# A fused attention and mixture-of-experts kernel: two more blocks of shared units ahead of the experts, fills behind sixteen more dispatches, eight output buffers, early gates

**Profile.** How to read it: one execution, slowest core, us unless ns; L and a number is a source line. 1 busy time by engine, 2 the same in 40 slices (tenths; PEclk the granted TensorE clock), 3 DMA queues, 4 the chain that set the end, 5 groups by cost and what they waited for, 6 DMA issues and landing times.

```text
span 389.3 us, 9803 instructions
## 1 busy us (share of the span) xinstructions
PE 324.1 (83%) x2395; PEld 232.7 (60%) x2396; DVE 259.5 (67%) x982; ACT 216.4 (56%) x553; POOL 195.9 (50%) x239
## 2 busy tenths in 40 slices
PE   0697997868988985356799989999899999997597
PEld 0365755645765754224477656777677777775375
DVE  3477678877787888858845365566566666665774
ACT  0576686656665674244366455566566666663441
POOL 1553342114664675599877015566556656655300
PEclk9987586765565595559899999999999999999699
DMA  8903211212433454332753457987677777789953
GB/s 279 351 5 126 65 64 67 67 65 95 138 127 109 125 154 149 111 137 88 251 201 115 79 99 148 151 163 136 135 165 164 152 148 161 161 210 349 333 169 135
DMA packets 82108, 57.87 MB, mean 149 GB/s; under 512 B 58906, under 2 KB 75549, under 8 KB 82080
## 3 DMA queue, kind: packets, MB, share of 16 engines
q1 hardware_dynamic: 63648, 39.60, 37.9%
q0 software_dynamic: 6912, 17.84, 15.0%
q10 hardware_dynamic: 11520, 0.09, 1.8%
HBM read 24.58 MB, written 24.53 MB: 126 GB/s over the span
## 4 chain that ended last, share of the span: by engine, by line
PE 37%; DVE 9%; issue 6%; DMA 5%; POOL 3%; ACT 2%; SPq 1%; ACTq 0%; POOLq 0%; DVEq 0%
PE bank L738 19%; PE bank L753 12%; DMA ranked<-ctx_all 3%; PE bank L744 1%; PE bank L869 1%; PE bank L745 1%; PE bank L746 1%; DVE x_all L1375 1%; DMA ctx_all<-slot_rows 1%; POOL slot_rows L1449 1%; POOL ranked L1480 1%; DVE hid L1228 1%; DVE w L1030 1%; SPq L431 1%; ACT hh L550 1%
## 5 line engine op out<-in xcount | busy, mean ns | idle before, releaser
L1480 POOL DMA_INDIRECT ranked<-ctx_all x80 | 80.1, 1001 | 71.8 <-ACT ctx_all L592 41.9
L738 PE MATMUL bank<-w,ctx_all 128*128 x480 | 84.7, 313 | 0.9 <-DMA ctx_all<-slot_rows 0.9
L753 PE MATMUL bank<-w,hT 128*128 (+3 forms) x560 | 80.7, 275 | 5.6 <-ACT ctx_all L592 4.4
L1449 POOL DMA_INDIRECT slot_rows<-rows_all,slot_k x64 | 66.2, 1035 | 16.0 <-issue 14.1
L753 PEld LDWEIGHTS bank<-w,hT 128*128 128x128 f16 (+1 forms) x560 | 53.4, 99 | 20.3 <-issue 7.9
L545 ACT ACTIVATE silu<-bank 128x176 f32<-128x176 f32 x112 | 35.4, 316 | 40.5 <-issue 22.1
L550 ACT ACTIVATE hh<-hid 128x176 f16<-128x176 f32 x112 | 39.0, 348 | 32.4 <-DVE hid L1228 29.7
L1232 DVE TENSOR_TENSOR hh<-hid,hh 128x48 f16<-128x48 f32 x112 | 23.4, 209 | 50.1 <-ACT hh L550 48.6
L738 PEld LDWEIGHTS bank<-w,ctx_all 128*128 128x128 f16 x480 | 43.3, 98 | 18.0 <-issue 1.5
L1228 DVE SCALAR_TENSOR_TENSOR hid<-bank,silu 128x176 f32<-128x176 f32 x112 | 37.2, 332 | 10.8 <-ACT silu L545 10.0
L592 ACT ACTIVATE ctx_all<-bank,ctx_all 128x256 f32<-128x256 f32 x80 | 37.5, 469 | 6.4 <-DMA ranked<-ctx_all 5.5
(11 more groups left out here) (146 smaller groups left out, 569.2 us busy)
## 6 DMA issues: line engine op xcount, KB each, us to landing
wst<-w_dram SPq DMA_DIRECT2D x18, 608.0 KB, 4.0
w<-ranked SPq DMA_DIRECT2D x16, 512.0 KB, 9.6
slot_rows<-pad_rows SPq DMA_DIRECT2D x17, 144.0 KB
x_all<-x_dram SPq DMA_DIRECT2D x4, 512.0 KB, 8.9
ctx_all<-ctx_dram SPq DMA_DIRECT2D x1, 1536.0 KB, 11.2
out_dram<-x_all SPq DMA_DIRECT2D x3, 512.0 KB, 2.9
ctx_all<-slot_rows SPq DMA_TRANSPOSE x80
ctx_all<-slot_rows ACTq DMA_DIRECT2D x80, 1.0 KB
```

What stands on the lines that cost most here:

```text
L738: i = mm(U[j][:, 0:UP1], xt(2 * part + k), w[:, span(wcol + wpart * WH + k * UP1, UP1)], start=k == 0 and (wpart, part) == (0, 0), stop=k ...
L753: i = mm(y[:, 0:T], hT[0:rows, j, k * P:(k + 1) * P], w[0:rows, span(col, T)], start=start and n == 0, stop=stop and n == len(parts) - 1)
L1449: G.indirect_dma_start(scatter_rows, bass.IndirectOffsetOnAxis(ap=slot_k[:, b * TOPK + k:b * TOPK + k + 1], axis=0), rows32[:, b * ROW32:( ...
L1480: G.indirect_dma_start(ranked, bass.IndirectOffsetOnAxis(ap=pair(m)[1], axis=0), y_sb[:, m % YR, :], None, bounds_check=(TOPK + 1) * TOKEN ...
```

**Old kernel.**

- time, median of 3 runs: 392.92 us (392.09 to 397.2)
- profiled execution: time; span: 391.28 us; 389.3 us
- mean granted TensorE clock: 0.847 of full speed
- TensorE busy: 324.1 us (83%)
- VectorE, ScalarE, GpSimd busy: 259.5, 216.4, 195.9 us
- DMA moved: 57.87 MB, mean 149 GB/s
- 350 to 360 us: TensorE busy; DMA rate: 7.77 of 10 us; 348 GB/s
- 360 to 370 us: TensorE busy; DMA rate: 5.06 of 10 us; 332 GB/s
- 370 to 380 us: TensorE busy; DMA rate: 9.84 of 10 us; 174 GB/s

**Computes.**

```python
xt = x.reshape(-1, D)                                   # 2048 tokens of 256
scores = softmax(xt @ Wg.T)                             # 16 experts in 4 groups
topi = top_k(mask_to_best_2_groups(scores), 4)          # 4 experts for each token
h = silu(einsum('td,eid->eti', xt, W1)) * einsum('td,eid->eti', xt, W3)     # inner size 176
y = einsum('etd,te->td', einsum('eti,edi->etd', h, W2), combine)
z = silu(xt @ Ws1.T) * (xt @ Ws3.T) @ Ws2.T             # shared part, inner size 2 x 176
out = x + y + z
```

**Modification.** 28 units (B1 = 14 blocks) run ahead of the experts, and 4 in the drain; blocks 12 to 15 (from SUMS = 12 on) still get their tables from TensorE. Fills follow the dispatches of blocks 8 to 15 instead of 8 to 11, each ordered after the one before by a semaphore. There are eight output buffers; each has its own count of stores for which a table's loads wait, where one count, rounded up, held for all four. ScalarE's gates of the drain's first two units run inside the experts' last steps. In the drain VectorE does two adds behind each unit.

```diff
-        YR = 4
+        YR = 8
-        meta = reuse(MR * 2)
+        meta = sb("meta", [P, MR * 2])
-        B1 = 12
+        B1 = 14
+        SUMS = 12
-        SPACED = (8, 12)
+        SPACED = (8, B)
...
-            stored = [sp.value_load(done_i[0:1, k:k + 1], min_val=16, max_val=16 * NT // YR) for k in range(TOPK)]
             for k in range(TOPK):
+                stored = [sp.value_load(done_i[0:1, at:at + 1], min_val=16, max_val=16 * NT // YR) for at in range(k * YR, k * YR + YR)]
                 for m in range(YR):
-                    sp.wait_ge(y_out[m], stored[k])
+                    sp.wait_ge(y_out[YR - 1 - m], stored[m])
...
-                        wait(act, y_out[m], 4 * (t - m))
+                        wait(act, y_out[m], 2 * (t - m))
...
-            expert_pipeline(act, estep, 5)
+            def turn(s, step_v, r):
+                estep(s, step_v, r)
+                if r is None and s in (NT + 1, NT + 2):
+                    n = 2 * B1 + s - NT - 1
+                    gate(SH, n, n % 2, n % 2)
+            expert_pipeline(act, turn, 5)
...
-                b = n // 2 - 1
-                if n % 2 == 1 and b >= B1:
-                    add_tables(b, 0, 1)
-                    for a in range(B1 if b == B1 + 1 else b, b + 1 if b > B1 else b):
-                        add_tables(a, 2)
+                if n == 2 * B1 + 2:
+                    add_tables(SUMS, 0, 1)
+                    add_tables(SUMS + 1, 0, 1)
+                elif n == 2 * B1 + 3:
+                    add_tables(B1, 0, 1)
+                    add_tables(SUMS, 2)
+                    add_tables(SUMS + 1, 2)
+                elif n == 2 * B1 + 5:
+                    add_tables(B1 + 1, 0, 1, 2)
+                    add_tables(B1, 2)
...
             def adds(stage, n):
-                add_part(AHEAD + n - 2 * B1)
+                for i in range(2):
+                    add_part(AHEAD + 2 * (n - 2 * B1) + i)
...
                     if SPACED[0] <= b < SPACED[1]:
-                        wait(pool, spaced, TOPK * (b - SPACED[0]) + k)
+                        pool.wait_ge(spaced, 12 + TOPK * (b - SPACED[0]) + k)
                         G.memset(scratch[:, :], 0.0).then_inc(spaced, 1)
```

More of the change, by code:

```diff
@@ L200, in build @@
         tab_i = sb("tab_i", [1, 3 * NT], I32)
-        done_n = sb("done_n", [1, TOPK], I32)
-        done_s = sb("done_s", [1, TOPK], I32)
-        done_i = sb("done_i", [1, TOPK], I32)
         row_i, pair_i, exp_i = (tab_i[:, n * NT:(n + 1) * NT] for n in range(3))
@@ L210, in build @@
         RING = 4
-        YR = 4
+        YR = 8
         MR = 8
+        done_n = sb("done_n", [1, TOPK * YR], I32)
+        done_s = sb("done_s", [1, TOPK * YR], I32)
+        done_i = sb("done_i", [1, TOPK * YR], I32)
         _at = [0]
@@ L296, in build @@
         STEPS = B + 5
-        B1 = 12
+        B1 = 14
+        SUMS = 12
         POOL_LAG = 11
         PACED = 10
-        SPACED = (8, 12)
+        SPACED = (8, B)
         scratch = sb("scratch", [P, 2 * T])
-        spaced = sem("spaced")
+        spaced = S["r1_eps"]
         AFTER_COUNT = 5
@@ L454, in _ @@
                 sp.wait_ge(y_out[m], 16 * NT // YR)
-            for n in range(B1 // CB):
+            for n in range(SUMS // CB):
                 sp.wait_ge(acc_done, n + 1)
@@ L458, in _ @@
                              x_all[:, CB * n * T:CB * (n + 1) * T].rearrange("p (b t) -> p b t", t=T)).then_inc(S["out_written"], 16)
-            for b in range(B1, B):
-                sp.wait_ge(SH["y_ready"], b + 1)
+            for b in range(SUMS, B):
+                sp.wait_ge(SH["y_ready"], B1 + b - SUMS + 1)
                 sp.dma_start(out[b], x_all[:, span(b * T, T)]).then_inc(S["out_written"], 16)
-            sp.wait_ge(S["out_written"], 16 * (B1 // CB + B - B1))
+            sp.wait_ge(S["out_written"], 16 * (SUMS // CB + B - SUMS))
         @block.scalar
@@ L553, in units @@
                 tail = 1 if first > 0 else 0
-                if shared(n, 0, first, last):
-                    gate(SH, n, n % 2, n % (2 if tail else UF))
+                if shared(n, 0, first, last) and not (tail and n < 2 * first + 2):
+                    gate(SH, n, n % 2, n % 2 if tail else (n - 2 * B1) % UF)
                 if shared(n, T_LAG[tail], first, last):
@@ L598, in estep @@
                     if not isinstance(s, int):
-                        act.wait_ge(y_out[v], 4 * (s - MR - v) + 16)
+                        act.wait_ge(y_out[step_v % MR], 2 * (s - MR - step_v % MR) + 16)
                     load_pair(step_v)
@@ L760, in first_units @@
                     pe.wait_ge(S["wl_ready"], 2)
-                for name in (("thph_ready",), ("g_ready", "p_ready"), ("xt_ready",), ("pt_ready", "gmv_done"))[n] if n < 4 else ():
+                for name in (("xt_ready",), ("thph_ready",), ("g_ready", "p_ready"), ("pt_ready", "gmv_done"))[n] if n < 4 else ():
                     pe.wait_ge(S[name], B)
@@ L764, in first_units @@
                     wait(pe, SH["h_ready"], n - UF + 1)
-                    up(SH["up_mm"], n % UF, lambda k: xT_all[:, span((n // 2 * 4 + k) * P, P)], n % 2 * WU)
+                    up(SH["up_mm"], (n - 2 * B1) % UF, lambda k: xT_all[:, span((n // 2 * 4 + k) * P, P)], n % 2 * WU)
                 if n == 5:
@@ L795, in last_units @@
                     pe.wait_ge(SH["hT_ready"], n - 1)
-                    down(SH["dn_mm"], n % 2, YS[b - 1 - first], n % 2 * WU, start=n % 2 == 0, stop=False)
+                    down(SH["dn_mm"], n % 2, YS[b - 1 - SUMS], n % 2 * WU, start=n % 2 == 0, stop=False)
             def transpose_table():
@@ L866, in add_tables @@
                     if k >= added[0]:
-                        pe.wait_ge(*part_in(B1 // CB, k))
+                        pe.wait_ge(*part_in(SUMS // CB, k))
                         added[0] = k + 1
-                    i = mm(YS[b - B1][:, 0:T], ident, part(b // CB, k)[:, b % CB * T:(b % CB + 1) * T], start=False, stop=k == TOPK - 1)
+                    i = mm(YS[b - SUMS][:, 0:T], ident, part(b // CB, k)[:, b % CB * T:(b % CB + 1) * T],
+                           start=b < B1 and k == 0, stop=k == TOPK - 1)
                 if TOPK - 1 in ks:
@@ L1254, in rank_tiles @@
             def rank_tiles():
-                link(V.tensor_scalar(done_n[:, :], ntc[0:1, NE - TOPK:NE], float(YR - 1), None, ALU.add))
-                link(V.tensor_scalar(done_s[:, :], done_n[:, :], YR.bit_length() - 1, None, ALU.logical_shift_right))
+                tiles = ntc[0:1, NE - TOPK:NE].unsqueeze(2).broadcast_to([1, TOPK, YR])
+                others = c("first", 1)[:, 0:YR].unsqueeze(1).broadcast_to([1, TOPK, YR])
+                link(V.scalar_tensor_tensor(done_n[:, :].rearrange("p (k m) -> p k m", m=YR), tiles, float(P), others, ALU.mult, ALU.add))
+                link(V.tensor_scalar(done_s[:, :], done_n[:, :], (P * YR).bit_length() - 1, None, ALU.logical_shift_right))
                 V.tensor_scalar(done_i[:, :], done_s[:, :], 4, None, ALU.logical_shift_left)
@@ L1336, in first_units @@
                 if shared(n, 0, first, last):
-                    hidden(SH, n, n % 2, n % UF)
+                    hidden(SH, n, n % 2, (n - 2 * B1) % UF)
                 between("S", n)
@@ L1382, in _ @@
             shared_units(dve, last_units, B1, B, 0, adds)
-            for b in range(B1, B):
-                dve.wait_ge(sum_mm, b - B1 + 1)
+            for b in range(SUMS, B):
+                dve.wait_ge(sum_mm, b - SUMS + 1)
                 xs = x_all[:, span(b * T, T)]
-                V.scalar_tensor_tensor(xs, YS[b - B1][:, 0:T], 1 / WS, xs, ALU.mult, ALU.add).then_inc(SH["y_ready"], 1)
+                V.scalar_tensor_tensor(xs, YS[b - SUMS][:, 0:T], 1 / WS, xs, ALU.mult, ALU.add).then_inc(SH["y_ready"], 1)
         @block.gpsimd
```

**Outcome.** The edit cost 0.53% of the run time.

The changed kernel takes 395.0 us in the median (392.45 to 399.16, 34 runs), the kernel before 392.75 in the same comparison. The ratio is 1.0053, 95% interval 1.0032 to 1.0075: slower by half a per cent, about 2 us. Some executions, of either kernel, are slower as a whole, and the ratios leave these out, so a ratio can differ a little from the quotient of two medians. The two profiled executions differ by more (395.46 against 391.28 us, spans 393.6 and 389.3); I use the profiles for where the time lies, and the ratios for how much.

What follows compares the result with a forecast made beforehand. Bounds: experts waiting for all 64 dispatches, VectorE's adds and units in turn, last adds waiting for TensorE. Terms +5.8, -3.9, -1.3, -0.9, -1.5 gave -1.8 us, with slightly more allowed: 390.5 us, range 386 to 395.

Steps and rivals of the forecast that it cites:

- The experts start about 5.8 us later, and TensorE gains nothing from the move: Dispatch stage: fills delay the last dispatch and experts, +5.8 us; four units moved forward keep TensorE busy without gain there.
- Eight buffers shorten the experts' end by 0.9 us: End of the experts: eight output buffers absorb the late stores of the last tiles, estimated at -0.9 us.
- Four turns instead of eight, with early gates and fewer sums, shorten the drain by 6.7 us: Drain: four two-add turns -3.9 us, early gates about -1.3, shorter wait of the last adds about -1.5.
- 3.9 + 1.3: Drain: turns from 17.7 to 13.8 us, -3.9; early gates remove ScalarE's wait after the four first adds, about -1.3.
- The 1.5 us that I took from the last adds' wait for TensorE: Last output adds: of their 2.33 us wait for TensorE, about -1.5 us, since fewer table sums are left.
- The table loads should start slightly earlier relative to the tiles, because each buffer is waited for by its own count.: Table loads after the experts: a slightly earlier start relative to the tiles, no size given; adds cost as before.
- The strongest way to the other side: Drain: last rank's tables land 5.8 us later, VectorE stands before the third unit; about 396 us, no own chance given.
- Slightly more, for TensorE's shorter idle stretches: TensorE: a gain slightly beyond the summed -1.8 us, allowed for shorter idle stretches; no separate size given.

**Why the prediction was wrong.**

The forecast was 390.5 us, about 2 us less than before; the kernel became 0.5% slower (ratio 1.0053, interval 1.0032 to 1.0075), 395.0 us. The main cause is a wait of 5.2 us in the drain, the stretch after the experts in which VectorE adds the stored expert results (a table for each rank of expert) in turn with the last units. VectorE stood in front of the third of the four drain units for the last rank's tables. They came late because SyncE now reads 32 store counts instead of 4, eight ahead of each rank's loads, on top of the experts' later start. The wait holds up TensorE too, because the last rank's adds come in the middle of VectorE's turns. With the reads moved to an earlier idle time of SyncE the wait fell to 0.9 us and the ratio to 0.9995 (0.9955 to 1.0034); with one count per rank to 0.65 us and 0.9978; with the reads left and the last rank's adds put at the end the ratio was 0.995 (0.9912 to 0.9988). One count and the new order together gave 0.9971, so these are two handles on the same wait.

Point by point:

- **The experts start about 5.8 us later, and TensorE gains nothing from the move.** The size held roughly: the third expert tile moved by 6.5 us, from 223.31 to 229.77. The cause I gave, the fills that delay the last dispatch, was not what set it. With the fills taken back the last dispatch went out 4.8 us earlier and the first expert tile only 0.7; four units at TensorE's pace of 1.61 us (6.4 us in all) hold the experts back by themselves.
- **Eight buffers shorten the experts' end by 0.9 us.** TensorE's part was mis-sized: from the third expert tile to the last expert result it took 4.1 us less (134.4 against 138.6), and 3.3 less with the buffers alone. But the drain begins with VectorE's first add, which in the kernel before came at 358.51, ahead of TensorE's last wait. With the buffers alone it came 1.0 us sooner, counted from the third expert tile, and the time did not change measurably (0.9989, interval 0.9961 to 1.0017). For what starts the drain the sum came out close by luck: VectorE's first add came 4.7 us later, and 5.8 - 0.9 is 4.9, but the start was 6.5 us later and the gain 1.8.
- **Four turns instead of eight, with early gates and fewer sums, shorten the drain by 6.7 us.** This term of the sum holds only where the tables are there. From the first add to the end of the span the kernel before took 30.8 us, so the forecast was 24.1. With one count for each rank and the last rank's adds at the end it was 24.3, with the reads moved 25.2; in the changed kernel it was 30.4. That 24.3 meets 24.1 is partly luck. From the end of the four first adds to the end of the turns the kernel before took 19.7 us, the one with 24.3 us 13.4: 6.3 us less, where I had 3.9 + 1.3 = 5.2, mostly as the eight turns were 18.5 us and not 17.7. The 1.5 us that I took from the last adds' wait for TensorE did not come: that wait was 2.33 us before, 2.03 in the changed kernel and 2.29 in the one whose drain took 24.3.
- **"The table loads should start slightly earlier relative to the tiles, because each buffer is waited for by its own count."** This is the step that failed. I looked at what the count waits for and not at what it costs to have it. The loads were hardly held by stores, but by SyncE's program order: in both kernels they follow SyncE's last transpose and the reads behind it, by 2.6 us before the change and 5.1 us after it. The first one moved by 10.3 us, from 344.07 to 354.38, while VectorE's first add moved by 4.7; 7.8 of the 10.3 us are the later last transpose (341.45 and 349.26), 2.5 the reads. Ahead of the last rank the next eight reads held its first load from 370.45 to 375.12.
- **The strongest way to the other side** was named: the last rank's tables late, VectorE needing them after the second unit and standing before the third, about 396 us. That is what happened, at 395.0, but I had its lateness from the dispatches alone and gave it too little weight. Without the added reads the experts' later start leaves a wait of only 0.65 to 0.88 us; with them it is 5.2.
- **"Slightly more, for TensorE's shorter idle stretches"** did not come either: TensorE stood idle for 4.73 us behind the first adds (3.78 before) and for 4.13 us behind the wait for the table.

What stays open: the profile of the kernel with the reads moved has a drain 5.2 us shorter, and the medians fell by 2.3. In that execution the drain also began 1.8 us later, after an expert stage that was 1.6 us longer beside earlier table loads, so its span is 3.5 us shorter; the rest is within what single executions differ by. That the earlier loads made the expert stage longer isn't shown. Whether the fills cost anything at all wasn't settled (ratio with the old fills 1.0002, 0.9962 to 1.0043).

**What to carry to other kernels.**

Before a stage with several producers is shortened, list for each input when it is needed and when it comes, in the new order: here the work was taken out as planned, and a table that used to come in time became the bound. A finer wait condition has a price on the engine that must read it; read such values while that engine is idle, not between the transfers that they guard. And put the adds that need the latest input last, so that the wait for it doesn't hold up an engine that others wait for.

**What the hardware showed that I had not expected.**

- A read of one value into a SyncE register takes about 0.55 us: in the chain of waits of the kernel with the old fills, reads start at 368.42, 368.99 and 369.54. Eight of them and their waits held the next load back by 4.7 us (368.42 to 373.08).
- GpSimd's last indirect stores took twice as long as the others (1.9 to 2.0 us instead of 0.98). Why isn't shown: in the kernel before, three stores with 0.31 to 0.43 us between them, beside table loads at 326 to 348 GB/s, took 0.98 us each. GpSimd's timeline of the changed kernel, at the last stores:

```profile
363.10 0.98 POOL L1497 DMA_INDIRECT ranked<-ctx_all,meta  x1 [0.30 <-issue]
364.39 2.00 POOL L1497 DMA_INDIRECT ranked<-ctx_all,meta  x1 [0.30 <-ACT ctx_all L593]
366.69 1.97 POOL L1497 DMA_INDIRECT ranked<-ctx_all,meta  x1 [0.30 <-issue]
```

- TensorE's idle time behind VectorE also cost it its clock, in two places. After 4.73 us of idleness behind the four first adds, six matmuls of a unit took 1.97 us instead of 1.06, the lower level (1.2 GHz) instead of 2.4; the kernel before shows the same 1.97 us there, after 3.78 us. The second place is the wait for the table: behind 4.13 us of idleness the granted clock between 382.2 and 385.5 us was 0.53, where it was 1.00 in the kernel before and with the reads moved. The eight table sums at 382.24 took 3.47 us, where eight took 1.89 in the kernel before (at 375.23). TensorE's timeline of the changed kernel:

```profile
368.93 0.29 PE L752 MATMUL bank<-hal,hh 128*128 128x128 f16 x1 [4.73 <-DVE hh L1247]
...
369.23 1.97 PE L746 MATMUL bank<-w,xT_all 128*128 128x352 f16 x6
...
381.51 0.23 PE L752 MATMUL bank<-hal,hh 128*128 128x128 f16 x1 [4.13 <-DVE hh L1247]
...
382.24 3.47 PE L877 MATMUL bank<-w,par 128*128 128x256 f32 x8
```
